# Softmax attention: the residual sum formed in the projection's PSUM bank on TensorE

### What is the reference?

```python
x = x + _msa(_layernorm(x, ln1_w, ln1_b), w_qkv, w_proj)     # softmax attention, residual sum
x = x + _moe_mlp(_layernorm(x, ln2_w, ln2_b), gate_w, gate_b, w1, w2)

def _moe_mlp(x, gate_w, gate_b, w1, w2):
    logits = xf @ gate_w + gate_b
    one_hot = one_hot(argmax(logits, axis=-1), E)
```

### What was edited?

PE multiplies the old row of `h` by the identity into the projection's bank, ahead of its wait for the output copy; projection and gate products accumulate on it. DVE's addition is gone. ACT copies the sum from the bank to the row, after the first exponential of the next step (after the loop for the last one), and raises the semaphore that the addition raised. The seven gate operations follow the maxima 2 to 8 of their step where they followed 0 to 6. The wait for the gate's bias (`d_s_gb`) ahead of the first addition is left out.

```diff
--- before.py
+++ after.py
@@ -1158,10 +1158,14 @@
                     last.then_inc(d_s_fb, 1)
 
                 def d_project(f, bank):
+                    w = HS if gated(f) else D
+                    pe.matmul(bank[:, 0:w], k.ident, h[:, f, 0:w], start=True, stop=False, skip_group_check=True)
                     pe.wait_ge(d_s_fe, f + 1)
-                    last = pe.matmul(bank[:, 0:P], d_ot[:, f % C, 0:D], k.wproj[:], start=True, stop=True)
+                    last = pe.matmul(bank[:, 0:P], d_ot[:, f % C, 0:D], k.wproj[:], start=False, stop=True,
+                                     skip_group_check=True)
                     if gated(f):
-                        last = pe.matmul(bank[:, P:P + NE], d_ot[:, f % C, D:2 * D], gatew[:], start=True, stop=True)
+                        last = pe.matmul(bank[:, P:P + NE], d_ot[:, f % C, D:2 * D], gatew[:], start=False, stop=True,
+                                         skip_group_check=True)
                     last.then_inc(d_s_fp, 1)
 
                 def gate_shift(bank):
@@ -1631,11 +1635,6 @@
                     dve.wait_ge(d_s_fr, f + 1)
                     dve.tensor_tensor(d_on[:, f % C, :].rearrange("p (h e) -> p h e", h=H), heads[:, :, 0:E],
                                       d_den[:, f % C, :].unsqueeze(2).to_broadcast([P, H, E]), ALU.mult).then_inc(d_s_fo, 1)
-
-                def add(f, bank):
-                    dve.wait_ge(d_s_fp, f + 1)
-                    y = h[:, f, 0:HS if gated(f) else D]
-                    dve.tensor_tensor(y, y, bank[:, 0:HS if gated(f) else D], ALU.add).then_inc(d_s_fh, 1)
 
                 choice = [0]
 
@@ -1878,21 +1877,17 @@
                                     d_normalise(n - G, ring_bank(n, 1, 4))
                                 if j == 1:
                                     late_piece(n, kt)
-                                if n >= 10 and n % C == 2 and 4 * kt + j < 7:
-                                    choose((n - 10) // C, 4 * kt + j)
+                                if n >= 10 and n % C == 2 and 2 <= 4 * kt + j < 9:
+                                    choose((n - 10) // C, 4 * kt + j - 2)
                         elif n == NB - 2 and kt == 0:
                             for i in range(7):
                                 choose((n - 10) // C, i)
                         if n < 2 and kt == 1:
                             c_stats(LATE[1], n + 1)
-                        if kt == 3 and n == G:
-                            dve.wait_ge(d_s_gb, 1)
                         if kt == 1 and n >= G:
                             d_denominators(n - G, ring_bank(n, kt, 4))
                             if n + 2 >= NB:
                                 d_normalise(n - G, ring_bank(n, kt, 4))
-                        if kt == 3 and n >= G:
-                            add(n - G, ring_bank(n, kt, 4))
                         if kt == 3 and n == NB - 2:
                             at = dispatch_at(EARLY - 1) + C * NE
                             dve.wait_ge(d_s_fe, C * EARLY + 3)
@@ -2105,6 +2100,11 @@
                         n += C * NE + NE * (dispatched(f) == EARLY - 1)
                         wait(act, d_s_po, dispatched(f))
                     act.activation(d_ot[:, f % C, 0:n], bank[:, 0:n], ACT.Copy).then_inc(d_s_fe, 1)
+
+                def d_sum_out(f, bank):
+                    act.wait_ge(d_s_fp, f + 1)
+                    w = HS if gated(f) else D
+                    act.activation(h[:, f, 0:w], bank[:, 0:w], ACT.Copy).then_inc(d_s_fh, 1)
 
                 def d_numerators_out(n):
                     act.wait_ge(d_s_pv, n * C + C)
@@ -2218,12 +2218,15 @@
                             probs(n, kt, i)
                             if n < G:
                                 late_piece(n, kt, i)
+                            if i == 0 and kt == 0 and n > G:
+                                d_sum_out(n - 1 - G, ring_bank(n - 1, 3, 4))
                             if i == 2 and kt == 0 and n:
                                 d_numerators_out(n - 1)
                             if i == 1 and kt == 1 and n + 1 < NB:
                                 maxima_out(n + 1, ring_bank(n, 0, 4))
                             if i == 1 and kt == 3 and n >= G:
                                 d_output_out(n - G, ring_bank(n, 2, 4))
+                d_sum_out(NB - 1 - G, ring_bank(NB - 1, 3, 4))
 
                 def weights(j):
                     e = expert_of(act, j)
```

### Where does the old version spend its time?

How to read it: one execution, slowest core, us unless ns; L and a number is a source line. 1 busy time by engine, 2 the same in 40 slices (tenths; PEclk the granted TensorE clock), 3 DMA queues, 4 the chain that set the end, 5 groups by cost and what they waited for, 6 DMA issues and landing times.

```text
span 683.2 us, 16394 instructions
## 1 busy us (share of the span) xinstructions
PE 614.7 (90%) x5313; PEld 307.4 (45%) x5313; DVE 585.1 (86%) x1481; ACT 503.3 (74%) x1079; POOL 414.9 (61%) x931
## 2 busy tenths in 40 slices
PE   4688789988788788999999999999999999899994
PEld 2456566655554222222333332332332332599993
DVE  6888998998778988899999999999999994677552
ACT  3656687787646387888888888888888889856661
POOL 4323658666746652436676887887878871567553
PEclk9899999999989599999999999999999999999998
DMA  6563235334444121147110301203013010455710
GB/s 181 133 236 119 71 94 180 103 124 153 141 139 140 48 93 47 48 114 226 41 55 2 117 25 51 80 13 117 13 41 102 13 38 17 143 170 163 196 36 9
DMA packets 43459, 65.46 MB, mean 96 GB/s; under 512 B 7932, under 2 KB 37087, under 8 KB 40560
## 3 DMA queue, kind: packets, MB, share of 16 engines
q1 hardware_dynamic: 39792, 55.94, 27.3%
q0 software_dynamic: 3296, 8.41, 3.4%
q10 hardware_dynamic: 288, 0.07, 0.0%
HBM read 40.07 MB, written 21.47 MB: 90 GB/s over the span
## 4 chain that ended last, share of the span: by engine, by line
PE 55%; ACT 22%; DVE 12%; issue 6%; POOL 3%; SPq 1%; DMA 0%; ACTq 0%; POOLq 0%; DVEq 0%
PE bank L1121 12%; ACT arena L2094 11%; PE pair L1110 8%; PE bank L1082 7%; PE pair L1369 5%; DVE arena L1622 4%; DVE arena L1440 3%; PE pair L1378 3%; PE bank L1378 3%; PE bank L1132 2%; ACT arena L2063 2%; PE bank L963 2%; PE pair L1162 1%; PE pair L1017 1%; PE pair L1022 1%
## 5 line engine op out<-in xcount | busy, mean ns | idle before, releaser
L2094 ACT ACTIVATE arena<-pair 128x512 f32<-128x512 f32 x506 | 278.1, 603 | 53.0 <-PE pair L1110 51.1
L1622 DVE TENSOR_REDUCE arena<-bank 128x1 f32<-128x512 f32 x388 | 251.5, 682 | 10.4 <-PE bank L1082 7.3
L1110 PE MATMUL pair<-q_stack,k_stack 64*128 64x512 bf16 x506 | 158.8, 388 | 5.4 <-ACT arena L2094 4.8
L1082 PE MATMUL bank<-k_stack,q_stack 63*128 63x512 bf16 x388 | 136.7, 397 | 9.7 <-DVE arena L1622 5.6
L1121 PE MATMUL bank<-arena,values 128*9 128x512 f32 x1024 | 134.7, 598 | 1.6 <-ACT arena L2094 1.5
L1440 DVE TENSOR_TENSOR arena<-bank,cst 128x512 f32<-128x512 f32 x128 | 82.0, 681 | 13.7 <-PE bank L949 13.4
L1622 DVE TENSOR_REDUCE arena<-pair 128x1 f32<-128x512 f32 x124 | 84.3, 680 | 2.6 <-PE pair L1082 2.2
L751 POOL TENSOR_TENSOR arena<-arena 128x32 f32<-128x32 f32 (+6 forms) x312 | 68.4, 219 | 24.4
L1082 PEld LDWEIGHTS bank<-k_stack,q_stack 63*128 63x128 bf16 x388 | 33.2, 94 | 110.4 <-ACT arena L2099 25.8
L1110 PEld LDWEIGHTS pair<-q_stack,k_stack 64*128 64x128 bf16 x506 | 40.7, 94 | 47.4 <-ACT arena L2094 22.1
L1082 PE MATMUL pair<-k_stack,q_stack 63*128 63x512 bf16 x124 | 48.8, 393 | 0.8 <-ACT v_all L2119 0.3
(11 more groups left out here) (318 smaller groups left out, 1220.2 us busy)
## 6 DMA issues: line engine op xcount, KB each, us to landing
softmax_parts<-arena SPq DMA_DIRECT2D x8, 768.0 KB, 4.1
q_stack<-softmax_parts SPq DMA_DIRECT2D x48, 128.0 KB
k_stack<-softmax_parts SPq DMA_DIRECT2D x48, 128.0 KB
linear_parts<-arena SPq DMA_DIRECT2D x6, 768.0 KB, 3.7
q_stack<-linear_parts SPq DMA_DIRECT2D x36, 128.0 KB
k_stack<-linear_parts SPq DMA_DIRECT2D x36, 128.0 KB
arena<-in_L_ffn_w_dram SPq DMA_DIRECT2D x16, 256.0 KB, 4.8
v_all<-token_rows SPq DMA_DIRECT2D x20, 192.5 KB, 2.6
```

Of the source, the lines that this page charges most:

```text
L1082: pe.matmul(bank[:], qs[b % 2][rows, slot, qt * P:(qt + 1) * P], ks[b % 2][rows, slot, :], start=True, stop=True).then_inc(d_s_m, 1)
L1110: pe.matmul(score_bank(s)[:], ks[u][rows, 2 * g + x, kt * P:(kt + 1) * P], qs[u][rows, 2 * g + x, :], start=True, stop=True).then_inc(d_s_ ...
L1622: dve.reduce_max(mx[:, m % 2, col:col + 1], bank[:], AX).then_inc(d_s_mr, 1)
L2094: act.activation(pt[:, kt % 2, x, half, :], score_bank(s)[:], ACT.Exp, scale=SCALE).then_inc(d_s_e, 1)
```

### What were the times without the change?

| what | value |
|---|---|
| time, median of three runs | 683.97 us (683.31 to 684.8) |
| the profiled execution's own time | 684.97 us |
| its span | 683.2 us |
| PE busy | 614.7 us, 90% |
| DVE busy | 585.1 us, 86% |
| ACT busy | 503.3 us, 74% |
| GpSimd busy | 414.9 us, 61% |
| 340 to 550 us: PE, DVE, ACT, GpSimd busy | 206.98, 207.47, 181.77, 163.72 us of 210 |
| granted TensorE clock there | 1.00 |

### Faster or slower?

The kernel now needs 1.3% more time.

The changed kernel took 692.47 us (691.59 to 693.84), the kernel before 683.28 us in the same comparison. The ratio is 1.0132, 95% interval 1.0116 to 1.0148: 9.2 us slower, above the range of the forecast (677.5 to 690.5 us).

A forecast was written before the change was run, and what follows sets the result against it. DVE was taken to set the pace, PE and ACT close behind. Ordinary steps: -0.29 + 0.24 + 0.21 = +0.16 us, +3.4 us over 21; five gate steps -1.5 us; together about +2 us: 686.0 us, range 677.5 to 690.5.

The forecast's parts named there:

- credit of 0.29 us for the addition: Softmax stage, DVE: each of 26 head-group steps ends in a 0.29 us addition; without it DVE would need 10.31 us.
- DVE sets the pace: Softmax stage: additions stand 10.60 us apart with no idle time before reductions between them, so DVE was taken as the limit.
- The hold of 0.26 us: PE waits for DVE before the last quarter's third maximum; 0.26 us, about what PE can win when DVE gets ahead.
- The product on PE: Identity product, 136 f32 columns in two passes, ahead of the next step's scores; estimated to add 0.24 us per step.
- The copy on ACT: Copy of 136 columns after the step's first exponential, where ACT runs without a gap; lengthens ACT's queue by about 0.21 us.
- The other way that the forecast named: ACT's later idle gaps absorb the copy, looser banks the product; 26 times 0.29 us come off: 676.5 us; faster given 0.35.
- The gate steps: Five steps with seven small gate operations on DVE, where PE has room: the full 0.29 us won each, -1.5 us together.

### Why was the prediction wrong?

The forecast was 686.0 us, the time 692.47 us. Per step it set a credit of 0.29 us for the addition against two costs, 0.24 us for the product and 0.21 us for the copy. The costs were sized well; the credit was not there.

The table gives the kernels that were run. An ordinary step is a step of the softmax stage without the seven gate operations, measured from start to start of DVE's reciprocal; a gate step has them. In the runs beside the four variants the kernel before took 683.16 us.

| kernel | PE: identity product | ACT: copy behind the first exponential | DVE | ordinary step | median |
|---|---|---|---|---|---|
| before | no | no | addition | 10.59 us | 683.28 us |
| neither addition nor sum | no | no | nothing | 10.59 us | 682.54 us |
| copy on ACT, no identity product | no | yes | nothing | 10.77 us | 687.01 us |
| identity product, copy on DVE | yes | no | copy | 10.83 us | 689.68 us |
| identity product, ACT's copy ahead of the exponential | yes | no | nothing | 10.83 us | 687.84 us |
| the change | yes | yes | nothing | 11.00 us | 692.47 us |

**The main cause.** The change removes an addition that cost an ordinary step nothing and puts two pieces in series on the path that sets the pace: PE's scores, ACT's exponentials on them, and the score on PE that waits for an exponential. With the addition left out altogether, and nothing put in its place, the ordinary step stayed at 10.59 us and the kernel took 682.54 us (ratio 0.9992, 0.9982 to 1.0003). The identity product alone lengthens the step by 0.24 us, ACT's copy alone by 0.18 us, both together by 0.41 us.

**"DVE sets the pace" was the step that failed.** It was read from additions 10.60 us apart with no idle time between. But DVE was full because its work just fitted. The first maximum of the next step started on PE at 460.37 us, beside the first score, and ended at about 460.76 us by that score's 0.39 us; the addition ended at 460.83 us:
```profile
460.37 0.60 PE L1082 MATMUL bank<-k_stack,q_stack 63*128 63x512 bf16 x2
```
In three kernels DVE begins to reduce this maximum as long after the product's start: 0.46 us with the addition (460.37 to 460.83), 0.45 us with the addition left out (447.85 to 448.30) and 0.46 us after the change (386.23 to 386.69). Take the addition away and DVE waits for that maximum instead, 0.21 us. The -0.29 us of the forecast's sum, 7.5 us over its 26 steps, was therefore 0.00 in ordinary steps. Without it the sum is +0.45 us, near the measured +0.41. For the 21 steps that makes 9.5 us against 9.2 us measured; this second agreement is partly luck, as gate steps and a wait near the end, both below, have a share in the 9.2 us.

The trace of before showed it too. The chain of work that ended last, followed back from the end of the program, goes through this step without the addition and without any work of DVE:
```profile
460.44 0.33 PE pair L1110
460.77 0.02 issue
460.79 1.57 ACT arena L2094 x3
462.37 0.22 ACT fq_all L2111
...
462.73 0.63 ACT arena L2094
...
463.40 0.39 PE pair L1110
```

The Trainium skill's page "Perfetto Trace Analysis" says, under "Identifying the Most-Contended Engine", that the engine with the highest occupancy is the most contended one and is to be optimized first; TensorE it judges by other measures than its busy time. By that rule it is DVE here, with 207.47 of 210 us against 181.77 us on ACT and 163.72 us on GpSimd. The runs disagree: with 28 operations fewer on DVE, nothing clear of the noise was won. The Trainium skill's page "Perfetto Trace Analysis" also suggests, under "Optimizing Scalar/DVE Operations", that moving some work to ScalarE may make sense where DVE is saturated; here the copy on ACT cost 0.18 us a step, although ACT was busy for only 181.77 of 210 us.

**The hold of 0.26 us was not the room it was taken for.** The forecast took PE's wait of 0.26 us for DVE, before the third maximum of the last quarter, as what PE wins when DVE gets ahead. It stayed at 0.26 us. It hangs on a chain inside the same step: DVE starts the third quarter's first maximum when PE delivers it (after the change it waits 0.20 us for one just ahead), and from there its reductions and the division lead to the held maximum. From that start to the held product it takes 2.74 us, before the change and after it:
```profile
455.47 0.69 DVE L1622 TENSOR_REDUCE arena<-bank 128x1 f32<-128x512 f32 x1
...
458.21 0.39 PE L1082 MATMUL bank<-k_stack,q_stack 63*128 63x512 bf16 x1
```
```profile
381.10 0.69 DVE L1626 TENSOR_REDUCE arena<-bank 128x1 f32<-128x512 f32 x1
...
383.84 0.39 PE L1082 MATMUL bank<-k_stack,q_stack 63*128 63x512 bf16 x1
```
The addition is no part of that chain. DVE does hold PE there; what a shorter chain would bring, no run shows.

**The product on PE: right in size.** Estimated 0.24 us, measured 0.23 us in the trace after (from the first product of the row's piece to the next step's first score 0.78 instead of 0.55 us) and 0.24 us by the kernel that has it alone. The reason given, 136 columns in two passes, is not shown: the gate product, with 8 columns in two passes, put the next product 0.22 us behind its start too (460.15 to 460.37 us).

**The copy on ACT: right in place, its size 0.03 us too high by a slip.** Estimated 0.21 us, measured 0.18 us. The 0.52 us between exponentials was 1.57 us for three, divided by three, but the last of them runs its full 0.60 us: they start 0.485 us apart and overlap by 0.115 us, so the same working gives 0.29 - 0.115 = 0.175 us. The argument that the copy lies where ACT runs without a gap and PE waits for it held: with the copy one place earlier, ahead of the first exponential, the step fell from 11.00 to 10.83 us and the kernel to 687.84 us. The other way that the forecast named, that idle gaps later in the step take both pieces up, did not come about: each piece alone lengthened the step.

**The gate steps: wrong.** A gain of 0.29 us was forecast for each of five. Their intervals grew from 11.30 to 11.38 us on average, and those behind them from 10.59 to 10.85 us. Without any addition a gate step gained 0.13 us, less than half of what was forecast. The change also moves the seven gate operations two maxima on, so that the last of them comes behind the reciprocal. No run moved them alone, so their share in the 0.08 and 0.26 us stays open.

**A wait not seen.** In the last two steps two ring banks serve scores as well, and the fourth score of step 30 waits for the row's sum, which the copy writes (L2107 after the change). The addition came before that score; the copy comes after an exponential of the same step. The timeline of PE after, and of before:
```profile
574.10 0.60 PE L1110 MATMUL pair<-q_stack,k_stack 64*128 64x512 bf16 x3
...
575.43 0.37 PE L1110 MATMUL bank<-q_stack,k_stack 64*128 64x512 bf16 x1 [0.74 <-ACT h_all L2107]
```
```profile
567.83 0.63 PE L1110 MATMUL pair<-q_stack,k_stack 64*128 64x512 bf16 x3
...
568.43 0.37 PE L1110 MATMUL bank<-q_stack,k_stack 64*128 64x512 bf16 x1
```
From the first three scores to the fourth it takes 1.33 instead of 0.60 us. The interval between reciprocals around it grew by 0.98 us, and with the copy ahead of the exponential by only 0.17 us.

**The sum, from the reciprocals of both traces.** 15 ordinary intervals of +0.39 to +0.41 us make 6.04 us, five gate intervals with those behind them 0.38 + 1.30 = 1.68 us, the last steps 0.98 + 0.11 = 1.09 us: together 8.81 us, against 9.2 us between the medians.

### What carries over to other kernels?

An engine without idle time is not yet the one that sets the pace: look at when its inputs arrive. Here the next input landed just as DVE came to it, so the addition only filled a gap that the path over PE and ACT left, and could go without anything being won. Look also at whether the chain of work that ended last holds the operation at all. Before work is moved, leave it out and measure; in this kernel that put a bound on what the move could bring, and it was nothing that could be measured. ACT's copy had its better place in front of an exponential that waited for its input, not behind one that PE waits for; whether the identity product has such a place on PE, no run shows.

### What did the runs show of the hardware that was not expected?

DVE's copy of 128x136 f32 out of PSUM took as long as its addition with a second operand, 0.30 against 0.29 us. Two f32 products of 128 and of 8 columns, each in two passes with weights of 128x128, both put the next product 0.22 us behind their start (385.79 to 386.01 and 386.01 to 386.23 us after the change). ACT's copy, recorded with 0.28 us, lengthened the loop by 0.18 us behind an exponential and by nothing measurable in an idle gap. The two additions to the step added up within 0.01 us (0.24 + 0.18 against 0.41).
